# Wide attention: fp32 weights past the values in two column halves, denominators from GpSimd's sums

## What was changed

The weights stay in fp32 and are the moving side: the values (128 keys by 64) are held, and the two heads of a round go to partitions 0 to 63 and 64 to 127 of one bank. The output comes out with its columns on the partitions, so the transposes, ScalarE's copy and the split of weights and values go. GpSimd adds the four key blocks (three additions of 128x512); a product with ones sums these over the partitions; VectorE takes the reciprocal of 128x256 denominators and multiplies straight into `OT`. VectorE's low part of the queries moves behind maxima 2 and 3. `XS` and `XR` are views of buffers that are free by then.

```diff
--- before.py
+++ after.py
@@ -276,12 +276,13 @@
 
         KHL = sb("KHL", [P, SC], F16)
         KHX = sb("KHX", [P, SC], F16)
-        V65 = sb("V65", [P, 2, NK, XD + 1], F16)
+        VX = sb("VX", [P, NK, XD])
         QHI = view(1, 0, [NP, 2 * S], F16)
         QX = view(1, 2048, [NP, 2 * S], F16)
         NMW = sb("NMW", [P, NP, 4], F16)
         PX = view(0, 0, [2, NK, 512])
-        OX = sb("OX", [P, 2, NT, 2, XD])
+        XS = VP[1][:].rearrange("p t n -> p (t n)")[:, 0:1024].rearrange("p (b n) -> p b n", b=2)
+        XR = V0[:].rearrange("p t n -> p (t n)")
         OT = view(2, 0, [NP, S])
         FTH = view(3, 2048, [FFC, S])
         FF = view(2, 2048, [FFC, S])
@@ -751,8 +752,6 @@
             def wide_row(c):
 
                 pe.wait_ge(sig["xmax"], 4 * c + 4)
-                if c >= 3:
-                    pe.wait_ge(sig["oT"], c - 2)
                 for m in range(4):
                     ins = mm(PS[0:1, 6, m * P:m * P + P], NMW[:, c, m:m + 1], ident16[:], start=True, stop=True)
                 ins.then_inc(sig["row_ps"], 1)
@@ -768,29 +767,23 @@
                 mm(o, KHL[:, kt * P:kt * P + P], QHI[:, c, :], start=True, stop=False)
                 mm(o, KHX[:, kt * P:kt * P + P], QX[:, c, :], start=False, stop=True).then_inc(sig["sx_ps"], 1)
 
-            def wide_weigh(c, head):
-                if head == 0:
-                    pe.wait_ge(sig["xlo"], c + 1)
-                    pe.wait_ge(sig["xlo_pool"], c + 1)
-                    if c:
-                        pe.wait_ge(sig["ox"], c)
-                px = PX[:, c % 2].rearrange("p k n -> p (k n)")
-                for m in (2 * head, 2 * head + 1):
-                    o = bank(5, m * 65, 65)
-                    for kt in range(NK):
-                        for part in (0, 1):
-                            w_ = halves(px, part)[:, kt * 512 + m * P:kt * 512 + m * P + P]
-                            mm(o, w_, V65[:, 0, kt, :], start=kt == 0 and part == 0, stop=False)
-                            ins = mm(o[:, 0:XD], w_, V65[:, 1, kt, 0:XD], start=False, stop=kt == NK - 1 and part == 1)
-                if head:
-                    ins.then_inc(sig["pvx_ps"], 1)
-
-            def wide_out_transpose(c):
-                pe.wait_ge(sig["ox"], c + 1)
-                pe.wait_ge(sig["row"], min(c + 3, NP))
-                for t in range(NT):
-                    ins = tr(bank(6, t * P, P), OX[:, c % 2, t], ident[:])
-                ins.then_inc(sig["oT_ps"], 1)
+            def wide_weigh(c):
+
+                pe.wait_ge(sig["px"], NK * c + NK)
+                if c:
+                    pe.wait_ge(sig["oT"], c)
+                for kt in range(NK):
+                    for h in range(2):
+                        ins = mm(PS[h * XD:(h + 1) * XD, 5, 0:S], VX[:, kt, :], PX[:, c % 2, kt, h * S:h * S + S],
+                                 start=kt == 0, stop=kt == NK - 1, skip_group_check=True)
+                ins.then_inc(sig["pvx_ps"], 1)
+
+            def wide_sums(c):
+
+                pe.wait_ge(sig["xsum"], c + 1)
+                for h in range(2):
+                    ins = mm(PS[h * XD:(h + 1) * XD, 5, S:2 * S], ones[:, 0:XD], XS[:, c % 2, h * S:h * S + S], start=True, stop=True)
+                ins.then_inc(sig["den_ps"], 1)
 
             def wide_out(c):
                 pe.wait_ge(sig["oT"], c + 1)
@@ -842,14 +835,12 @@
                 if c < NP:
                     wide_scores(c, 2)
                     wide_scores(c, 3)
-                if 2 <= c:
-                    wide_out_transpose(c - 2)
                 if 1 <= c <= NP:
-                    wide_weigh(c - 1, 0)
+                    wide_weigh(c - 1)
                 if c + 1 < NP:
                     wide_row(c + 1)
                 if 1 <= c <= NP:
-                    wide_weigh(c - 1, 1)
+                    wide_sums(c - 1)
                 if 2 <= c:
                     wide_out(c - 2)
                 if c >= NP:
@@ -1087,11 +1078,8 @@
                 act.wait_ge(sig["sx_ps"], NK * c + kt + 1)
                 if c >= 2 and kt == 0:
                     act.wait_ge(sig["pvx_ps"], c - 1)
+                    act.wait_ge(sig["xsum"], c - 1)
                 f(PX[:, c % 2, kt, :], bank(3 + (NK * c + kt) % 2), ACT.Exp, scale=float(XD) ** -0.5, bias=LN_LIFT[:]).then_inc(*did("px"))
-
-            def wide_oT(c):
-                act.wait_ge(sig["oT_ps"], c + 1)
-                f(OT[:, c, :], bank(6, 0, S), ACT.Copy).then_inc(*did("oT"))
 
             def wide_tanh(i):
                 act.wait_ge(sig["ff_ps"], i + 1)
@@ -1108,8 +1096,6 @@
                             wide_tanh(c + 2 - NP)
                     if c < NP:
                         wide_exp(c, kt)
-                if 2 <= c:
-                    wide_oT(c - 2)
                 if c + 1 < NP:
                     wide_row(c + 1)
 
@@ -1193,7 +1179,6 @@
             g_.memset(ONE8[:].rearrange("p (g c) -> p g c", c=ROWS + DH)[:, :, 0:DH], 1.0).then_inc(*did("one8_set"))
             g_.memset(VBD[:], 0.0).then_inc(*did())
             g_.memset(maskl[:], 0.0).then_inc(*did())
-            g_.memset(V65[:], 1.0).then_inc(*did())
             settle()
             g_.memset(KHX[0:64, :], 0.0).then_inc(*did())
             settle()
@@ -1264,10 +1249,19 @@
             attention(2, 0)
             attention(2, 1, [nothing] * 7 + [lambda: inverse_root(1, 0, True)], AT_21)
             inverse_root(1, 1, True)
+            def wide_sums(c):
+
+                if c >= 2:
+                    pool.wait_ge(sig["den_ps"], c - 1)
+                pool.wait_ge(sig["px"], NK * c + 2)
+                g_.tensor_tensor(XS[:, c % 2], PX[:, c % 2, 0], PX[:, c % 2, 1], ALU.add).then_inc(*did())
+                for kt in range(2, NK):
+                    settle()
+                    pool.wait_ge(sig["px"], NK * c + kt + 1)
+                    g_.tensor_tensor(XS[:, c % 2], XS[:, c % 2], PX[:, c % 2, kt], ALU.add).then_inc(*did("xsum" if kt == NK - 1 else None))
+
             for c in range(NP):
-                pool.wait_ge(sig["px"], NK * c + NK)
-                a = PX[:, c % 2].rearrange("p k n -> p (k n)")[:, 1024:2048]
-                g_.tensor_tensor(halves(a, 1), a, halves(a, 0), ALU.subtract).then_inc(*did("xlo_pool"))
+                wide_sums(c)
             inverse_root(NT)
             for t in range(NT):
                 inverse_root(1, t)
@@ -1602,9 +1596,7 @@
             def wide_values():
                 dve.wait_ge(sig["single_ps"], SINGLE_PS["xv"])
                 vps = bank(6, 0, NK * XD).rearrange("p (k d) -> p k d", k=NK)
-                v.tensor_copy(V65[:, 0, :, 0:XD], vps).then_inc(*did())
-                settle()
-                v.tensor_tensor(V65[:, 1, :, 0:XD], vps, V65[:, 0, :, 0:XD], ALU.subtract).then_inc(*did("xkv"))
+                v.tensor_copy(VX[:], vps).then_inc(*did("xkv"))
 
             wide_keys()
             for t in range(NT):
@@ -1720,21 +1712,13 @@
                 dve.wait_ge(sig["xmx_ps"], n + 1)
                 v.tensor_reduce(NMW[:, c, m:m + 1], bank(1 + n % 2 if n else 3), AX.X, ALU.max, negate=True).then_inc(*did("xmax"))
 
-            def wide_low_weights(c):
-                dve.wait_ge(sig["px"], NK * c + 2)
-                a = PX[:, c % 2].rearrange("p k n -> p (k n)")[:, 0:1024]
-                v.tensor_tensor(halves(a, 1), a, halves(a, 0), ALU.subtract).then_inc(*did("xlo"))
-
             def wide_norm(c):
+
                 dve.wait_ge(sig["pvx_ps"], c + 1)
-                o = bank(5, 0, 260).rearrange("p (h t d) -> p t h d", h=2, t=NT)
-                rec = sm(XREC, 4)
-                v.reciprocal(rec, bank(5, 0, 260).rearrange("p (a d) -> p a d", d=65)[:, :, XD]).then_inc(*did())
-                settle()
-                rb = rec.rearrange("p (h t) -> p t h", h=2)
-                for t in range(NT):
-                    v.tensor_tensor(OX[:, c % 2, t], o[:, t, :, 0:XD], rb[:, t].unsqueeze(2).to_broadcast([P, 2, XD]), ALU.mult).then_inc(
-                        *did("ox" if t == NT - 1 else None))
+                dve.wait_ge(sig["den_ps"], c + 1)
+                v.reciprocal(XR, bank(5, S, S)).then_inc(*did())
+                settle()
+                v.tensor_tensor(OT[:, c, :], bank(5, 0, S), XR, ALU.mult).then_inc(*did("oT"))
 
             def wide_ff(i):
 
@@ -1762,15 +1746,13 @@
                     wide_max(c + 1, 1)
                 if 2 <= c <= NP + 1:
                     wide_norm(c - 2)
+                if c + 1 < NP:
+                    wide_max(c + 1, 2)
+                    wide_max(c + 1, 3)
                 if c + 2 < NP:
                     wide_low(c + 2)
                 else:
                     wide_ff(c + 2 - NP)
-                if c + 1 < NP:
-                    wide_max(c + 1, 2)
-                    wide_max(c + 1, 3)
-                if c < NP:
-                    wide_low_weights(c)
             dve.wait_ge(sig["y_ps"], NT)
```

## What the kernel has to compute

```python
q = (xn @ Wq).reshape(b, n, HEADS, DIM_HEAD).transpose(0, 2, 1, 3) * scale
kv = cn @ Wkv
k, v = (kv[..., :DIM_HEAD], kv[..., DIM_HEAD:])
sim = jnp.einsum('bhid,bjd->bhij', q, k)
attn = jax.nn.softmax(sim, axis=-1)
out = jnp.einsum('bhij,bjd->bhid', attn, v)
out = out.transpose(0, 2, 1, 3).reshape(b, n, INNER) @ Wo
...
```

## Where the time went without the edit

| | |
|---|---|
| time, median of 3 runs | 235.59 us |
| the profiled execution | 234.65 us, span 232.9 us on its slowest core |
| TensorE busy in the span | 194.5 us (83%) |
| VectorE busy | 152.2 us (65%) |
| ScalarE busy | 79.3 us (34%) |
| GpSimd busy | 62.2 us (27%) |
| from 156 to 164 us (inside the wide attention) | TensorE 7.75 us, VectorE 7.48, ScalarE 4.42, GpSimd 2.73; granted clock 1.00 |
| one maximum on VectorE (L1721) | 692 ns, 32 of them |
| low weights on VectorE (L1726) / GpSimd (L1270) | 2362 / 2098 ns, 8 of each |
| one division of 128x128 on VectorE (L1736) | 286 ns by the mean of its records |
| a 256-column product on VectorE (L1742) | 0.42 us |
| two transposes on TensorE (L792) | 0.4 us a round, loads included |
| one exponential on ScalarE (L1090) | 684 ns, 32 of them |

### One profiled run, no edit

One profiled execution on the slowest core, in us unless ns is written; L12 is line 12 of the kernel. 1 busy time (PEld: TensorE's weight loads), 2 busy tenths in 40 slices (PEclk: granted clock), 3 DMA queues, 4 the chain that ended last, 5 costly groups with the idle time before them and its releaser, 6 DMA issues.

```text
span 232.9 us, 5156 instructions; the slowest of 8 cores (229.7 to 232.9 us)
## 1 busy us (share of the span) xinstructions
PE 194.5 (83%) x2128; PEld 139.3 (60%) x2129; DVE 152.2 (65%) x374; ACT 79.3 (34%) x152; POOL 62.2 (27%) x83
## 2 busy tenths in 40 slices
PE   4796888779599777897887767899999999799992
PEld 3484554536336455653646633576767788688892
DVE  7589567294872966755344668889999963462354
ACT  3046671426101521424331136466655541010000
POOL 8973427950161010000001103342123340100001
PEclk9998999999858999999759999999999999889999
DMA  4999991000000000000000000000000000000000
GB/s 101 233 248 336 353 323 43 3 1 3 3 0 0 0 4 0 0 3 0 3 0 3 0 0 3 0 4 3 0 3 0 4 3 3 0 0 3 0 0 23
DMA packets 2039, 9.94 MB, mean 43 GB/s; under 512 B 224, under 2 KB 864, under 8 KB 1760
## 3 DMA queue, kind: packets, MB, share of 16 engines
q1 hardware_dynamic: 2016, 9.61, 14.0%
HBM read 9.48 MB, written 0.13 MB: 41 GB/s over the span
## 4 chain that ended last, share of the span: by engine, by line
PE 53%; DVE 30%; ACT 7%; issue 4%; DMA 3%; POOL 2%; SPq 1%; POOLq 0%; DVEq 0%; ACTq 0%
PE PS L888 6%; DVE NMW L1721 4%; PE PS L473 3%; DVE NMP L1362 3%; DMA R<-in_rows 3%; PE PS L783 3%; PE PS L738 2%; PE PS L401 2%; PE PS L903 2%; PE PS L784 2%; PE PS L554 2%; DVE K L1327 2%; PE PS L447 2%; PE PS L798 2%; PE PS L417 2%
## 5 line engine op out<-in xcount | busy, mean ns | idle before, releaser
L1270 POOL TENSOR_TENSOR AREA<-AREA 128x1024 f16<-128x1024 f32 x8 | 16.8, 2098 | 42.5 <-ACT AREA L1090 42.5
L1090 ACT ACTIVATE AREA<-PS,LN_LIFT 128x512 f32<-128x512 f32 x32 | 20.3, 684 | 15.2 <-PE PS L769 15.2
L1150 POOL TENSOR_TENSOR SM<-SM,powm 128x1 f32<-128x1 f32 (+2 forms) x12 | 7.5, 622 | 66.8 <-DVE SM L1298 66.8
L931 ACT ACTIVATE AREA<-PS,LN_LIFT 128x512 f32<-128x512 f32 (+1 forms) x24 | 15.0, 632 | 24.0 <-PE PS L451 17.9
L401 PE MATMUL PS<-identb 128*128 128x128 bf16 x267 | 20.6, 241 | 2.7 <-POOL identb L1139 2.1
L1721 DVE TENSOR_REDUCE NMW<-PS 128x1 f16<-128x512 f32 x32 | 20.8, 692 | 2.1 <-PE PS L749 1.8
L401 PEld LDWEIGHTS PS<-identb 128*128 128x128 bf16 x267 | 18.9, 110 | 4.8 <-POOL identb L1139 2.1
L1362 DVE TENSOR_REDUCE NMP<-PS 128x4 f16<-128x512 f32 (+2 forms) x24 | 14.2, 626 | 7.4 <-PE PS L418 7.1
L1726 DVE TENSOR_TENSOR AREA<-AREA 128x1024 f16<-128x1024 f32 x8 | 18.9, 2362 | 0.2
L783 PE MATMUL PS<-V,AREA 128*128 128x65 f16 x256 | 17.5, 193 | 0.0
L784 PE MATMUL PS<-V,AREA 128*128 128x64 f16 x256 | 17.5, 194 | 0.0
(11 more groups left out here) (299 smaller groups left out, 416.0 us busy)
## 6 DMA issues: line engine op xcount, KB each, us to landing
W<-in_w SPq DMA_DIRECT2D x1, 3460.0 KB, 30.7
W<-in_w SPq DMA_DIRECT2D x1, 2400.0 KB, 20.9
AREA<-in_convrows SPq DMA_DIRECT2D x1, 768.0 KB, 12.7
AREA<-in_w SPq DMA_DIRECT2D x1, 512.0 KB, 8.6
R<-in_rows SPq DMA_DIRECT2D x1, 512.0 KB, 10.0
W<-in_w SPq DMA_DIRECT2D x1, 416.0 KB, 13.8
W<-in_w SPq DMA_DIRECT2D x1, 259.0 KB, 7.9
W<-in_w SPq DMA_DIRECT2D x1, 256.0 KB, 4.0
```

What stands on the lines that cost most here:

```text
L931: f(PN[:, n % RING, 0:HG * nq], bank(4 + n % 2, 0, HG * nq), func, scale=scale, bias=bias).then_inc(*did("p"))
L1090: f(PX[:, c % 2, kt, :], bank(3 + (NK * c + kt) % 2), ACT.Exp, scale=float(XD) ** -0.5, bias=LN_LIFT[:]).then_inc(*did("px"))
L1270: g_.tensor_tensor(halves(a, 1), a, halves(a, 0), ALU.subtract).then_inc(*did("xlo_pool"))
```

## Expected

One round per pair of heads, 6.88 us, was taken as the bound, with TensorE nearly full; the new loop sums to 7.0 us. With about 2 us gained early and about 1 given back at the end: 235.0 us, range 231.0 to 241.0.

## Measured

Run time went up by 1.0%.

The changed kernel takes 237.14 us, median of 20 runs, against 234.62 us before, also of 20 runs. The ratio is 1.0105, with a 95% interval of 1.0081 to 1.0129: slower by 1%, clear of the noise. (Some executions of both kernels ran in a slower state, up to 257 us; they are left out of the ratio.) The profiled execution took 235.74 us, its slowest core spanned 234.0 us.

The account below looks back on a forecast made before the run.

Parts of the forecast that it names:

- a loop of 7.0 us: One round of the wide attention: maximum 0.3, maxima 1.3, norm 2.3, weighing 1.75, row 0.4, sums 0.45, output 0.5 us.
- 2 us gained in the first two rounds: First two rounds: low weights delayed maxima there and no norm waits yet, so about 2 us gained.
- 0.6 lost in the full rounds: The six full rounds: they return nothing and may lose 0.1 us each.
- 1 lost at the end: End of the stage: GpSimd's last adds and the longer norm give back about 1 us.
- products in two column halves overlap: Weighing and sums on TensorE: half the full-width price, 1.75 us for the values and 0.45 for the sums.
- only rival: Column halves do not overlap: weighing and sums 4.4 us, round 9.1, kernel 251; no chance of its own stated.

## Looking back

### Why the prediction missed: a loop of 7.0 us that is 7.3

The forecast was 235.0 us, essentially no change, and the kernel became 1.05% slower (237.14 against 234.62 us). In terms of the stage, the forecast had 2 us gained in the first two rounds, 0.6 lost in the full rounds and 1 lost at the end; measured are 1.1 gained, 2.2 lost and 0.9 lost.

**The main cause.** The new form puts VectorE's norm, the reciprocal of 128x256 denominators (1.75 us) and a product (0.42 us), between one weighing and the next, because both weighings use one bank of PSUM. TensorE stands idle for it in every full round, 0.36 us in the one timed, and the round takes 7.30 us where it took 6.89. Two runs show it. With the reciprocal replaced by a copy the rounds took 6.87 us and the kernel 0.997 of the time before. With all the work kept, and ScalarE copying the bank out (0.6 us) so that the weighing need not wait for the norm, they took 6.87 us as well, and the kernel 1.001 of the time before. The second has the same reciprocal, so the hold on the bank is the cost.

The order of VectorE's program has a part in it. In one round of the changed kernel the sums were in the bank at 162.2 us; VectorE was idle until 163.07, then took two maxima of the next heads, and began the norm at 164.28 (start us, us, engine, line, operation; in brackets the idle time before it and its releaser):

```profile
161.52 0.65 PE L785 MATMUL PS<-VP,ones 128*64 128x256 f32 x4
...
163.07 1.29 DVE L1713 TENSOR_REDUCE NMW<-PS 128x1 f16<-128x512 f32 x2 [1.96 <-PE PS L750]
...
164.28 1.75 DVE L1719 RECIPROCAL V<-PS 128x256 f32<-128x256 f32 x1
```

 Whether a norm ahead of these maxima would spare the wait, or only make the maxima late, no run here tells.

**That products in two column halves overlap: right.** The prediction took it from fp32 products in four narrow column groups, and named no overlap as its only rival (251 us, from rounds of 9.1 us; its own terms add up to 9.2). With all of one head issued before the other the weighing grew from 1.95 to 2.83 us and the kernel took 1.04 of the time before, so the low price comes from neighbours in different halves. The Trainium skill says so too: "TensorE: Matmul & The Clock Gate", Part 3 on packing, has small products whose outputs start in different column groups run concurrently, and the trace agrees with these two times.

**That the loop runs through the norm: right; its length: wrong.** The prediction laid a loop through one round: the product for the maxima on TensorE, two maxima and the norm on VectorE, then weighing, shift row, sums and output projection on TensorE. This is the step that failed: "together 7.0 us. So the six full rounds return nothing and may lose 0.1 us each." The terms, from one round of the changed kernel:

| term of the loop, us | predicted | measured |
|---|---|---|
| maximum on TensorE to VectorE's start | 0.3 | 0.25 |
| two maxima | 1.3 | 1.21 |
| norm | 2.3 | 2.35 |
| weighing | 1.75 | 1.95 |
| row | 0.4 | 0.31 |
| sums | 0.45 | 0.59 |
| output projection | 0.5 | 0.64 |
| sum | 7.0 | 7.30 |

The norm was priced well from two short reciprocals. What was short are weighing, sums and output, 0.48 us together; maxima and row were 0.23 too long, so that part of the error cancelled by luck. The prediction had taken the price of a record inside a run of its kind for weighing and sums, and the old place's price for the output (0.53). In the new place each of the three stands behind products of another width. A loss of 0.4 us in each of the four distances from row 2 to row 6, and of 0.56 in the last, where the old kernel's round was shorter (6.74), makes 2.2 us instead of the 0.6 forecast.

**The gain in the first two rounds: half in size, and for another reason.** The prediction named 2 us, since VectorE's low weights (2.36 us a round) had delayed the maxima there. It is 1.1, nearly all of it in the first distance (6.61 to 5.51; the second went from 6.08 to 6.05). VectorE's timeline of the first distance on a core at full clock, before (row copies at 136.50 and 143.11 us) and after (133.83 and 139.34):

```profile
140.62 0.69 DVE L1716 TENSOR_TENSOR AREA<-PS,AREA 64x512 f16<-64x512 f32 x1 [1.01 <-ACT AREA L1080]
...
141.34 1.29 DVE L1721 TENSOR_REDUCE NMW<-PS 128x1 f16<-128x512 f32 x2
...
142.67 2.64 DVE L1726 TENSOR_TENSOR AREA<-AREA 128x1024 f16<-128x1024 f32 x1
```
```profile
137.53 1.29 DVE L1713 TENSOR_REDUCE NMW<-PS 128x1 f16<-128x512 f32 x2 [0.59 <-PE PS L750]
...
138.86 0.69 DVE L1708 TENSOR_TENSOR AREA<-PS,AREA 64x512 f16<-64x512 f32 x1
```

The low weights (L1726) stand behind the maxima that the row needed, so they did not delay it. What stood before these maxima was the low part of the queries (L1716), for which VectorE waited 1.01 us and which took 0.69. The change moved it behind them (L1708), and they start 3.70 us after the row copy instead of 4.84. This is read from the traces; no run makes this move alone. In the second distance the low weights did delay the maxima (142.67 to 145.19 us), but there the new kernel puts the whole weighing of 1.88 us ahead of the row where the old one had half of its own, and TensorE is busy 5.89 of the 6.05 us.

**The end: right in size, for one of its two reasons.** About 1 us was forecast for GpSimd's last additions and the longer norm, and it is 0.9. The additions have no part in it: with two of the three left out the end did not change (18.70 us). With the reciprocals replaced by copies it fell to 17.28, below the 17.83 of the kernel before, so it is the reciprocals that cost there.

**Even without the wait, little was to be had.** With the wait gone the rounds take 6.87 us against 6.89 before. Weighing, sums and output cost TensorE 1.88 + 0.58 + 0.64 = 3.1 us, as weighing, transposes and output did before (2.2, 0.4 and 0.53). VectorE's low weights, 2.36 us a round, were not what the full rounds had waited for: they do not stand in the old kernel's chain of such a round.

Not settled: the path through this stage accounts for 1.9 us, the medians differ by 2.5, and the two profiled executions by 1.1. The interval of the ratio allows both, and no run here tells whether something outside the stage costs the rest.

### What to carry to other kernels

When a new form makes a result broader before it is divided, ask who holds the PSUM bank in the meantime: a reciprocal costs by the column, 6.2 ns each here, and the next product into that bank waits for all of it. Look also at what the dividing engine does between the arrival of the sums and the division. Copying the bank out with an engine that had time was cheap here (0.60 us on ScalarE); "TensorEngine Tiling (Array Packing)" in the Trainium skill warns in its part on the PSUM bottleneck that emptying PSUM may bound a tiled TensorE; here that came true through a wait that made each round 0.43 us longer and not through a busy engine. And price each term of such a loop in the place where it will stand: three products taken at the price they have among their own kind hid most of a loss of 0.4 us a round. And when a change carries a small move of order along, give it a term of its own: by the traces, nearly the whole gain of the first rounds lies there.

### What the runs showed of the hardware

- Products with 64 weight columns in the two halves of the array ran in pairs: 16 fp32 records of 256 columns took 1.88 us with the halves interleaved (1.95 behind an idle stretch), 2.83 us with one half after the other. A full-width record costs 14.2 / 64 = 0.22 us, so that 16 one by one would be 3.5 us. In the second order TensorE must have run records of the later half ahead of its turn, since more than the one pair at the border overlapped.
- What a short group costs TensorE hung on what stood before it. The sums' two pairs of records took 0.58 us behind the row's products, and 0.43 straight behind a weighing, which is also in halves. The output's four records took 0.64 us behind the sums and 0.44 behind a full-width product (near the end, in the kernel with the copy for the reciprocal). That the change of width is the reason is a reading; no run isolates it.
- GpSimd's three additions of 128x512, 1.27 us each, ran beside VectorE's reciprocals and maxima from PSUM without slowing them: a maximum took 687 ns and a reciprocal 1751, against 687 and 1752 with two of the additions left out.

Weighing, sums and output in direct succession, in the kernel whose bank ScalarE copies out, near the end (start us, us, what):

```profile
185.02 1.88 PE PS L778 x16
186.89 0.43 PE PS L786 x4
187.32 0.64 PE PS L792 x4
187.97 0.43 PE PS L801 x2
```
